# Causal values in two float16 parts, and another order at a row's opening, in a decoder layer on one core

## The chip, the cores and the metric

The kernel runs on one core of a Trainium2 chip. The time is the device time of one execution in microseconds (us). The core has five engines that run their own instruction streams and meet at semaphores: TensorE (PE in the rows; its weight loads PEld), VectorE (DVE), ScalarE (ACT), GpSimd (POOL) and SyncE (SP), which issues the transfers.

## The reference

One decoder layer over x of 2048 tokens by 256: causal self-attention with rotated queries and keys, cross-attention with 16 heads over 1601 context rows, and a quantised feed-forward network. Only the first stage is touched by the change:

```python
def _L0_attn_ref(x, Wq, Wk, Wv):
    Q = jnp.einsum('btd,ed->bte', x, Wq)
    K = jnp.einsum('btd,ed->bte', x, Wk)
    V = jnp.einsum('btd,ed->bte', x, Wv)
    Qr = _rotate(Q, cos, sin)
    Kr = _rotate(K, cos, sin)
    scores = jnp.einsum('bqd,bkd->bqk', Qr, Kr) / jnp.sqrt(jnp.float32(d))
    mask = jnp.tril(jnp.ones((T, T), dtype=bool), k=1)
    scores = jnp.where(mask[None, :, :], scores, -jnp.inf)
    attn = jax.nn.softmax(scores, axis=-1)
    out = jnp.einsum('bqk,bkd->bqd', attn, V)
    return out
...
x = x + _L0_attn_ref(_layernorm(x, axis=-1), L0_attn_Wq, L0_attn_Wk, L0_attn_Wv)
x = x + _L0_xattn_ref(_layernorm(x, axis=-1), ctx_1024, ctx_1024, mask_BxS2_ik0, ...)
x = x + _L0_ffn_ref(_layernorm(x, axis=-1), ...)
```

A query sees the key after it too (`k=1`). Everything is float32, T is 2048 and d is 256.

## The kernel before

The stage `attend` treats the 2048 queries as 16 rows (tiles of 128 queries). For row i the scores against its first (i+1)·128+1 keys are computed (`scores`, lines 1023 to 1027: queries and keys are each held as a high and a low float16 part, and three products of parts are summed, plus a mask, into the four PSUM banks of `s_ps`). VectorE takes the maximum of the row (`row_max`, L856) and makes of it the bias of the exponential (L859); ScalarE takes the exponential into float32 `probs` (L571), with the row's sum beside it. There is one `s_ps`, so the next row's scores wait for the exponential of this row (`probs_ready`).

The probabilities are then needed with keys on partitions. A row's key tiles are taken in groups of up to four: TensorE transposes a group into one of two PSUM tiles `tp` (`transposes`, L1035), ScalarE copies it to SBUF (`probsT`, L579), and TensorE multiplies it with the values (`values`, L1049, two calls of half a group) into `o_ps`, which the row accumulates over all its groups. There are 43 groups with 151 key tiles; rows 0 to 15 open with groups 0, 1, 2, 3, 5, 7, 9, 11, 14, 17, 20, 23, 27, 31, 35 and 39. When a row is through, VectorE divides by the row's sum, adds x (`residual`, L863 and L865) and takes the statistics for the next layernorm (L868, L869). `values` of the next row waits for that (`x1_done`), as `o_ps` is one tile.

Around this, every engine works through a table of other tasks, written by hand in `Plan.write`: for each group g a list `mid[g]`, which stands between the two halves of the previous group's values, and a list `end[g]` behind them. All engines walk the same lists, each with its own part of a task. The tasks are layernorms (ln), turning of activations (turn), projections of queries and keys (qk, ql), values (v), context keys and values (ctx, kv), the units of the cross-attention (un), its key and query features (kh, kf, qt, q, qm) and, from group 14 on, 52 units "max": a product of key and query features (L996) whose maximum VectorE reads (L845). The products of tasks take PSUM banks in turn: four banks up to row 1, three up to row 5, two up to row 9, and then one (bank 4) up to row 15, since the scores grow into the others. A task's first product waits until the bank's previous user has been read (`freed`).

The order around a row's opening (group g, row i) is: TensorE scores(i+1), transposes(g), first half of values(g-1), mid[g], second half, end[g]; VectorE row_max(i+1), residual(i-1) with its statistics, mid[g], end[g]. In the openings from group 14 on the max units stand in end[g] alone.

Two further stages follow, cross-attention and the feed-forward network; they are left as they are.

## Time and profile before

| | |
|---|---|
| Time, median of 3 runs (lowest to highest) | 928.86 us (928.1 to 930.16) |
| Profiled execution, its own time / its span | 930.64 us / 928.8 us |
| Causal stage within the span | 0 to 311.6 us |
| TensorE busy | 827.7 us (89%) |
| VectorE busy | 739.1 us (80%) |
| ScalarE busy | 650.8 us (70%) |
| GpSimd busy | 207.9 us (22%) |
| Value products (L1049) | 302, 391 ns mean |

The span is what the profile shows of one execution; what lies around it makes the execution's own time. A timeline row is: start, duration, engine, line, operation, output <- inputs, count, and in brackets the idle time ahead of it on its engine and who ended it. Pieces of one kind that follow each other are one row. Matmuls overlap, so the distance from one start to the next tells more than a duration.

### The profile page before, as it was taken

How to read it: one execution, taken by the hardware profiler on the slowest of the kernel's cores; microseconds unless marked ns; L12 is line 12 of the kernel's file. 1: busy time of each engine (PE TensorE's matmuls, PEld its weight loads, DVE VectorE, ACT ScalarE, POOL GpSimd, SP SyncE). 2: the span in 40 equal slices, each digit the busy share in tenths (PEclk: the TensorE clock that was granted, in tenths of full speed). 3: DMA queues.
4: the chain of work that ended last, by engine and by line, in shares of the span. 5: the costliest groups of instructions: out<-in, count | busy, mean ns of one | idle time of the engine just before them, and what ended most of it. 6: DMA issues, size and time to landing. Idle time of an engine off the chain costs nothing. (4 is left out here: it accounts for less than half of the span.)

```text
span 928.8 us, 18207 instructions
## 1 busy us (share of the span) xinstructions
PE 827.7 (89%) x7174; PEld 368.7 (40%) x7174; DVE 739.1 (80%) x1398; ACT 650.8 (70%) x1163; POOL 207.9 (22%) x278
## 2 busy tenths in 40 slices
PE   7889788899888889999999999999999998976675
PEld 5545566555555323222323232322232222334454
DVE  5456854655444889999999999999999997649976
ACT  1332542422322699999999999999999999854783
POOL 1260442300000001033133303330101000602652
PEclk9899999999999899999999999999999999989999
DMA  8000000000000200000000000000000000000002
GB/s 292 24 23 1 1 1 1 1 1 1 1 0 1 92 1 2 2 2 2 2 2 2 2 2 2 2 2 1 2 2 2 2 2 2 1 0 1 1 12 80
DMA packets 8995, 13.31 MB, mean 14 GB/s; under 512 B 1037, under 2 KB 7118, under 8 KB 8654
## 3 DMA queue, kind: packets, MB, share of 16 engines
q1 hardware_dynamic: 8910, 12.15, 3.9%
q8 instruction: 57, 0.93, 0.4%
q14 instruction: 28, 0.23, 0.1%
HBM read 9.92 MB, written 2.10 MB: 13 GB/s over the span
## 5 line engine op out<-in xcount | busy, mean ns | idle before, releaser
L1463 ACT ACTIVATE xprobs<-xs_ps 128x512 f32<-128x512 f32 x819 | 436.0, 597 | 26.6 <-PE xs_ps L1593 12.6
L1490 DVE TENSOR_REDUCE part_max<-m_ps 128x1 f32<-128x512 f32 x704 | 426.8, 680 | 12.8 <-PE m_ps L1569 10.9
L1604 PE MATMUL xo_ps<-xprobs,values_sb 128*32 128x256 f32 (+1 forms) x3328 | 268.3, 393 | 12.2 <-ACT outT L1439 6.9
L1593 PE MATMUL xs_ps<-q_feats,key_feats 52*128 52x512 f16 x819 | 245.7, 385 | 5.9 <-ACT xprobs L1463 4.4
L1569 PE MATMUL m_ps<-key_feats,q_feats 50*128 50x512 f16 x704 | 215.6, 384 | 0.0
L1604 PEld LDWEIGHTS xo_ps<-xprobs,values_sb 128*32 128x32 f32 (+1 forms) x3328 | 67.5, 108 | 149.8 <-ACT xprobs L1463 124.3
L1593 PEld LDWEIGHTS xs_ps<-q_feats,key_feats 52*128 52x128 f16 x819 | 54.2, 94 | 177.5 <-ACT xprobs L1463 142.6
L579 ACT ACTIVATE probsT<-tp 128x512 f32<-128x512 f32 (+3 forms) x43 | 23.2, 542 | 107.9 <-PE tp L1035 107.9
L1049 PE MATMUL o_ps<-v_sb,probsT 128*128 128x256 f32 x302 | 79.7, 391 | 3.4 <-DVE x_sb L865 2.3
L1049 PEld LDWEIGHTS o_ps<-v_sb,probsT 128*128 128x128 f32 x302 | 53.8, 193 | 15.8 <-issue 6.3
L1270 POOL TENSOR_TENSOR normal<-out_sb,xtotal_inv 128x256 f32<-128x256 f32 x16 | 9.9, 618 | 211.6 <-DVE xtotal_inv L1280 211.6
L1743 PE MATMUL h_ps<-xT,w1q 128*128 128x512 f16 (+2 forms) x192 | 36.4, 335 | 15.1 <-DVE conv L1887 12.2
L1569 PEld LDWEIGHTS m_ps<-key_feats,q_feats 50*128 50x128 f16 x704 | 46.4, 93 | 3.7 <-DVE part_max L1490 3.6
L845 DVE TENSOR_REDUCE part_max<-aux_ps 128x1 f32<-128x512 f32 x41 | 28.5, 695 | 20.9 <-PE aux_ps L996 20.4
L856 DVE TENSOR_REDUCE neg_row<-s_ps 128x1 f32<-128x129 f32 (+15 forms) x16 | 20.6, 1289 | 29.7 <-PE s_ps L1027 29.7
L1873 POOL TENSOR_TENSOR act_out<-act_out,quant_bc 128x768 f32<-128x768 f32 (+1 forms) x19 | 32.7, 1758 | 40.0 <-ACT quant_bc L1836 40.0
L1367 POOL TENSOR_SCALAR shift<-xneg_max 128x16 f32<-128x16 f32 x15 | 3.0, 203 | 171.0 <-DVE xneg_max L1499 171.0
L1023 PE MATMUL s_ps<-kT_high,qT_high 128*128 128x512 f16 (+4 forms) x86 | 28.9, 339 | 7.1 <-ACT probs L571 4.6
L1823 ACT ACTIVATE conv<-h_ps,cb_sb,cw_scaled 128x768 f32<-128x768 f32 (+1 forms) x24 | 22.0, 915 | 15.3 <-PE h_ps L1743 15.2
L1743 PEld LDWEIGHTS h_ps<-xT,w1q 128*128 128x128 bf16 x192 | 17.7, 104 | 33.9 <-issue 21.5
L1026 PE MATMUL s_ps<-kT_low,qT_high 128*128 128x512 f16 (+4 forms) x86 | 28.7, 339 | 0.0
L1027 PE MATMUL s_ps<-kT_high,qT_low 128*128 128x512 f16 (+4 forms) x86 | 28.4, 339 | 0.0
(287 smaller groups left out, 1095.9 us busy)
## 6 DMA issues: line engine op xcount, KB each, us to landing
out_dram<-x_sb SPq DMA_DIRECT2D x8, 256.0 KB, 2.2
x_sb<-x_dram SPq DMA_DIRECT2D x3, 512.0 KB, 10.3
cos_sb<-cos_dram SPq DMA_DIRECT2D x4, 256.0 KB, 4.8
sin_sb<-sin_dram SPq DMA_DIRECT2D x4, 256.0 KB, 5.3
ctx_sb<-ctx_in_dram SPq DMA_DIRECT2D x1, 1024.0 KB
q_feats<-max_rows SPq DMA_DIRECT2D x64, 2.0 KB
w1f<-w_dram SPq DMA_DIRECT2D x1, 1024.0 KB, 6.2
w2f<-w_dram SPq DMA_DIRECT2D x1, 1024.0 KB, 8.3
```

The lines of the kernel that those rows point to most:

```text
L845: nc.vector.tensor_reduce(part_max[r][:, t, h, c:c + 1], aux("max", n), AX.X, ALU.max).then_inc(cross.max_read, 1)
L1023: nc.tensor.matmul(s_ps[:, cols], q_high[:, c, :], k_high[:, c, cols], start=c == 0, stop=False)
L1026: nc.tensor.matmul(s_ps[:, cols], q_high[:, c, :], k_low[:, c, cols], start=False, stop=False)
L1027: last = nc.tensor.matmul(s_ps[:, cols], q_low[:, c, :], k_high[:, c, cols], start=False, stop=c == CH - 1)
L1049: last = nc.tensor.matmul(o_ps[:, 0:D], probsT[0:k, g % 4, n * P:(n + 1) * P], v_sb[0:k, j, :], start=j == 0, stop=g == THROUGH[i] - 1 and ...
L1463: nc.scalar.activation(probs[n % 2][0:keys, h, :], score_bank(r, k, h)[0:keys, :], ACT.Exp, scale=1.0 / GAIN).then_inc(exps_done, 1)
L1490: nc.vector.tensor_reduce(parts[:, t, h, c:c + 1], bank[:], AX.X, ALU.max).then_inc(max_read, 1)
L1569: last = nc.tensor.matmul(bank[:], q_feats[r % GROUPS][half, h // 2, t * P:(t + 1) * P], key_feats[half, pair, c * BANK:(c + 1) * BANK], s ...
L1593: nc.tensor.matmul(score_bank(r, k, h)[0:keys, :], key_feats[half, (r % GROUPS * HG + h) // 2, k * P:k * P + keys], q_feats[r % GROUPS][ha ...
L1604: last = nc.tensor.matmul(o_ps[h * 32:(h + 1) * 32, cols], values_sb[0:keys, k, g * HG + h, :], probs[n % 2][0:keys, h, cols], start=k == ...
L1743: last = nc.tensor.matmul(h_ps[i % 2][:, lo:hi], w1q[:, c, f * P:(f + 1) * P], xT[part][:, c, a + lo:a + hi], start=c == 0 and part == 0, ...
L1873: nc.gpsimd.tensor_tensor(act_out[:, f, a:e], act_out[:, f, a:e], quant_bc[b % 2][:, 0:e - a], ALU.mult).then_inc(scaled, 1)
```

## The change

Values and transposed probabilities are held as a high float16 part and a low one (what the high part leaves). The products are high·high, high·low and low·high, so three float16 products stand for one float32 product. The high part of the probabilities is ScalarE's copy (now to float16), the low part a subtraction on VectorE (`low_probs`), one for each group. The transposes of group g+2, which overwrite `tp`, and the second half of `values` now wait for it (`tp_parted`). The values' low parts are 8 subtractions more. To keep the parts within float16 the value weights are scaled by a unit (as the query and key weights were), the row's sum is multiplied with it in `residual`, and the exponentials are lifted by a constant (`LIFT`). The first half of `values` is now all products with the high probabilities, and the second half those with the low ones.

At a row's opening TensorE now finishes the previous row's values first, with the mid tasks between, and then does scores(i+1) and transposes(g). VectorE does mid[g], residual(i-1), row_max(i+1), low_probs(g) and then the statistics. In the table, ctx2, ctx3, kv3, kv4, ln3, ln4, ql2 and ql5 move, and the max units stand in the openings' mid[g] too.

```diff
@@ class Plan @@
-        add(-2, "ln0 ln1 ctx0 ctx1 nm0 nm1 ws0 kv0 turn0 turn1 wt0 kv1 wu0 ln2 qk1 kv2 nm2 qk0 ctx2 ctx3 kv3 ql1 v0 ql0 v1 turn2 turn3 kv4")
-        add(-1, "zp0 zp1 kv5 qk3 ln3 ln4")
+        add(-2, "ln0 ln1 ctx0 ctx1 nm0 nm1 ws0 kv0 turn0 turn1 wt0 kv1 wu0 ln2 qk1 kv2 nm2 qk0 kv3 ql1 v0 ql0 v1 ctx2 ctx3 turn2 turn3")
+        add(-1, "zp0 zp1 kv4 kv5 qk3")
...
         for g in range(14, NG):
-            opening = g == first_group(GROUP[g][0])
-            for where in ((self.end,) if opening else (self.mid, self.end)):
+            for where in (self.mid, self.end):
@@ attend: ScalarE, VectorE @@
-                nc.scalar.activation(probsT[:, g % 4, 0:n], tp[g % 2][:, 0:n], ACT.Copy).then_inc(tp_copied, 1)
+                nc.scalar.activation(pT_high[:, g % 4, 0:n], tp[g % 2][:, 0:n], ACT.Copy).then_inc(tp_copied, 1)
...
-                v_steps.then(nc.vector.tensor_tensor(wa_square[:].rearrange("p j c d -> p c j d"), wa_sb[:, :, 0:2, :], wa_sb[:, :, 0:2, :], ALU.mult))
+                v_steps.then(nc.vector.tensor_tensor(wa_square[:].rearrange("p j c d -> p c j d"), wa_sb[:], wa_sb[:], ALU.mult))
...
+                nc.vector.tensor_scalar(wa_sb[:, :, 2, :], wa_sb[:, :, 2, :], part_unit[:, 2:3], None, ALU.mult).then_inc(v_weights, 1)
...
+                    elif kind == "v":
+                        dve.wait_ge(v_copied, n + 1)
+                        nc.vector.tensor_tensor(v_low[:, 2 * n:2 * n + 2, :], aux("v", n).rearrange("p (t d) -> p t d", t=2),
+                                                v_high[:, 2 * n:2 * n + 2, :], ALU.subtract).then_inc(v_parted, 1)
...
+            def low_probs(g):
+                n = len(GROUP[g][1]) * P
+                dve.wait_ge(tp_copied, g + 1)
+                if g >= 4:
+                    dve.wait_ge(pv_done, g - 3)
+                nc.vector.tensor_tensor(pT_low[:, g % 4, 0:n], tp[g % 2][:, 0:n], pT_high[:, g % 4, 0:n], ALU.subtract).then_inc(tp_parted, 1)
...
             for g, (i, tiles) in enumerate(GROUP):
-                if g == first_group(i):
+                opening = g == first_group(i)
+                if not opening:
+                    low_probs(g)
+                tasks(PLAN.mid[g])
+                if opening:
+                    if i:
+                        residual(i - 1)
                     if i + 1 < TILES:
                         row_max(i + 1)
+                    low_probs(g)
                     if i:
-                        residual(i - 1)
-                tasks(PLAN.mid[g])
+                        row_moments(i - 1)
                 tasks(PLAN.end[g])
@@ attend: TensorE @@
                 if g >= 2:
-                    pe.wait_ge(tp_copied, g - 1)
+                    pe.wait_ge(tp_parted, g - 1)
...
+                else:
+                    pe.wait_ge(tp_parted, g + 1)
+                for j in tiles:
                     n = j - tiles[0]
                     k = min(P, width(i) - j * P)
-                    last = nc.tensor.matmul(o_ps[:, 0:D], probsT[0:k, g % 4, n * P:(n + 1) * P], v_sb[0:k, j, :],
-                                            start=j == 0, stop=g == THROUGH[i] - 1 and j == tiles[-1])
...
+                    if half == 0:
+                        nc.tensor.matmul(o_ps[:, 0:D], pT_high[0:k, g % 4, cols], v_high[0:k, j, :], start=j == 0, stop=False)
+                        nc.tensor.matmul(o_ps[:, 0:D], pT_high[0:k, g % 4, cols], v_low[0:k, j, :], start=False, stop=False)
+                    else:
+                        last = nc.tensor.matmul(o_ps[:, 0:D], pT_low[0:k, g % 4, cols], v_high[0:k, j, :],
+                                                start=False, stop=g == THROUGH[i] - 1 and j == tiles[-1])
...
             for g, (i, tiles) in enumerate(GROUP):
-                if g == first_group(i):
-                    pe.wait_ge(probs_ready, i + 1)
-                    if i + 1 < TILES:
-                        scores(i + 1)
-                transposes(g)
+                opening = g == first_group(i)
+                if not opening:
+                    transposes(g)
                 if g:
                     values(g - 1, 0)
                 tasks(PLAN.mid[g])
                 if g:
                     values(g - 1, 1)
+                if opening:
+                    pe.wait_ge(probs_ready, i + 1)
+                    if i + 1 < TILES:
+                        scores(i + 1)
+                    transposes(g)
                 tasks(PLAN.end[g])
```

TensorE at the opening of row 8 (group 14), kernel before, from the end of scores(9) (L1023 to L1027) to the first max unit (L996); L1035 are the transposes, L1049 the value products of group 13:

```order
L1023 MATMUL s_ps<-kT_high,qT_high_93 128x257
L1025 MATMUL s_ps<-causal,ident_b 128x129
L1026 MATMUL s_ps<-kT_low,qT_high_93 128x257
L1027 MATMUL s_ps<-kT_high,qT_low_94 128x257
L1023 MATMUL s_ps<-kT_high,qT_high_93 128x257
L1026 MATMUL s_ps<-kT_low,qT_high_93 128x257
L1027 MATMUL s_ps<-kT_high,qT_low_94 128x257
L1035 MATMUL tp_0<-ident,probs_0_105 128x128 [waits tp2_copied]
L1035 MATMUL tp_0<-ident,probs_0_105 128x128 x3
L1049 MATMUL o_ps<-v_sb,probsT 128x256 [waits v_copied,tp2_copied]
L996 MATMUL aux_ps<-key_feats,q_wide 128x512 [waits wide_ready,kf_copied,feats_read]
```

The same place in the changed kernel, from the key and query features (L982, L1005), which there stood ahead of scores(9), to the first scores (L1048); L1077, L1078 and L1080 are the value products, L1021 the max units:

```order
L982 MATMUL aux_ps<-ident_h,key_tok_127 128x128 [waits mask_done,v_parted,high_ready,low_ready]
L982 MATMUL aux_ps<-ident_h,key_tok_127 128x128 x7
L1005 MATMUL s_ps<-ident_h,q_tok 128x128 [waits v_parted,q_tok_ready]
L1005 MATMUL s_ps<-ident_h,q_tok 128x128 x7
L1077 MATMUL o_ps<-v_high,probsT_high 128x256 [waits feats_full,v_parted,tp2_copied]
L1078 MATMUL o_ps<-v_low,probsT_high 128x256
L1021 MATMUL aux_ps<-key_feats,q_wide 128x512 [waits wide_ready,kf_copied,feats_read]
L1021 MATMUL s_ps<-key_feats,q_wide 128x512 [waits feats_read]
L1080 MATMUL o_ps<-v_high,probsT_low 128x256 [waits tp2_parted]
L1048 MATMUL s_ps<-kT_high,qT_high_93 128x512 [waits qk_low,probs_ready]
```

Two max units, one of which waits for `wide_ready` and `feats_read`, now stand between the value products of group 13, and scores(9) behind them.

VectorE at the opening of row 12 (group 27), kernel before: the maximum of row 13 (L856) with its bias, the residual of row 11 (L863, L865), its statistics, and the read of max units (L845):

```order
L856 TENSOR_REDUCE neg_row<-s_ps 128x1
L859 TENSOR_SCALAR bias<-neg_row,exp_scale 128x1
L863 RECIPROCAL total_inv<-total 128x1
L865 SCALAR_TENSOR_TENSOR x_sb<-o_ps,total_inv,x_sb 128x256
L868 BN_STATS stats<-x_sb 128x6
L869 BN_AGGR meanvar<-stats 128x2
L845 TENSOR_REDUCE part_max_87<-aux_ps 128x1 x2
```

The same place in the changed kernel, where L863 and L866 are maximum and bias, L877 to L880 the residual, L873 is `low_probs` and L852 reads max units:

```order
L877 TENSOR_SCALAR total<-total,part_unit 128x1
L878 RECIPROCAL total_inv<-total 128x1
L880 SCALAR_TENSOR_TENSOR x_sb<-o_ps,total_inv,x_sb 128x256
L863 TENSOR_REDUCE neg_row<-s_ps 128x1
L866 TENSOR_SCALAR bias<-neg_row,exp_scale 128x1
L873 TENSOR_TENSOR probsT_low<-tp_1,probsT_high 128x512
L885 BN_STATS stats<-x_sb 128x6
L886 BN_AGGR meanvar<-stats 128x2
L852 TENSOR_REDUCE part_max_87<-aux_ps 128x1
L873 TENSOR_TENSOR probsT_low<-tp_0,probsT_high 128x512
L852 TENSOR_REDUCE part_max_87<-aux_ps 128x1
```

The residual has moved ahead of the maximum, and a `low_probs` stands between the bias and the statistics.

## Rows read from the trace of the kernel before

**Rows 1.** Windows between openings: length; busy us of PE, PEld, DVE, ACT, POOL; clock.
```profile
40.49:143.67 103.18, 89.43 (x427) 55.01 (x426) 64.73 (x160) 39.18 (x80) 36.43 (x46) 0.97 0.02 6
143.67:166.53 22.86, 20.14 (x127) 14.21 (x125) 8.86 (x17) 6.09 (x11) 10.33 (x11) 1.00 0.00 1
166.53:180.21 13.68, 11.75 (x60) 7.02 (x59) 10.70 (x22) 7.56 (x11) 4.62 (x8) 1.00 0.01 1
199.87:247.41 47.54, 43.70 (x233) 27.36 (x230) 23.87 (x43) 13.88 (x21) 0.00 (x0) 1.00 0.00 1
247.41:271.85 24.44, 20.12 (x101) 12.78 (x99) 10.13 (x17) 6.63 (x8) 0.00 (x0) 1.00 0.00 0
271.85:285.50 13.65, 12.81 (x71) 9.17 (x70) 7.58 (x14) 5.02 (x7) 0.62 (x3) 1.00 0.00 1
285.50:294.77 9.27, 9.12 (x49) 7.32 (x48) 1.26 (x4) 3.66 (x5) 0.00 (x0) 1.00 0.00 1
```

**Rows 2.** Timeline (start, us, instruction): narrow float16 scores; values at the end.
```profile
227.44 0.27 PE L1023 MATMUL s_ps<-kT_high,qT_high 128*128 128x257 f16 x1
...
227.66 0.27 PE L1027 MATMUL s_ps<-kT_high,qT_low 128*128 128x257 f16 x1
...
291.23 3.62 PE L1049 MATMUL o_ps<-v_sb,probsT 128*128 128x256 f32 x16
```

**Rows 3.** Groups of VectorE, shapes apart: busy us, mean ns, idle before.
```profile
L845 DVE TENSOR_REDUCE part_max<-s_ps 128x1 f32<-128x512 f32 x23 | 15.0, 680 | 0.0
...
L723 DVE TENSOR_TENSOR k_f<-s_ps,bx_sb 128x256 f32<-128x256 f32 x9 | 3.8, 419 | 13.7 <-PE s_ps L945 13.7
...
L714 DVE SCALAR_TENSOR_TENSOR turned<-s_ps,part_unit,cos_sb 128x512 f32<-128x512 f32 x4 | 3.0, 748 | 2.8 <-PE s_ps L918 2.8
...
L856 DVE TENSOR_REDUCE neg_row<-s_ps 128x1 f32<-128x2048 f32 x1 | 2.3, 2292 | 4.5 <-PE s_ps L1027 4.5
```

**Rows 4.** Timeline, start of the stage to row 6.
```profile
10.93 1.23 DVE L729 TENSOR_TENSOR wa_square<-wa_sb 128x1024 f32<-128x1024 f32 x1 [2.84 <-DMA wa_sb<-wa_dram]
...
55.35 0.48 PE L1023 MATMUL s_ps<-kT_high,qT_high 128*128 128x385 f16 x1 [2.16 <-ACT probs L571]
...
107.81 0.38 PE L1023 MATMUL s_ps<-kT_high,qT_high 128*128 128x512 f16 x1 [2.05 <-ACT probs L571]
...
108.71 0.35 DVE L780 TENSOR_SCALAR bq_scaled<-bx_sb,q_unit 128x256 f32<-128x256 f32 x1
```

**Rows 5.** Windows around a wait of TensorE, columns as in rows 1.
```profile
26.00:29.00 3.00, 0.11 (x1) 0.14 (x1) 2.74 (x5) 1.26 (x2) 0.18 (x1) 0.82 0.01 3
29.00:35.00 6.00, 6.00 (x11) 3.46 (x12) 1.95 (x4) 0.00 (x0) 3.44 (x4) 0.52 0.28 90
55.30:58.50 3.20, 3.15 (x12) 2.06 (x12) 2.90 (x9) 1.17 (x2) 2.23 (x3) 0.50 0.31 97
```

**Rows 6.** Timeline, opening of row 8.
```profile
163.23 0.38 PE L1023 MATMUL s_ps<-kT_high,qT_high 128*128 128x512 f16 x1 [0.30 <-POOL kT_low L627]
...
164.06 1.80 POOL L650 MEMSET q_wide<- 128x2048 f16 x1
...
165.95 2.06 ACT L557 ACTIVATE q_wide<-s_ps 50x1024 f16<-50x1024 f16 x2 [4.01 <-POOL q_wide L650]
...
168.04 1.02 ACT L558 ACTIVATE q_feats<-s_ps 128x1024 f16<-128x1024 f16 x1
...
169.12 0.39 PE L996 MATMUL aux_ps<-key_feats,q_wide 128*128 128x512 f16 x1 [1.36 <-ACT q_feats L558]
```

**Rows 7.** Timeline, row 11.
```profile
212.59 1.89 DVE L856 TENSOR_REDUCE neg_row<-s_ps 128x1 f32<-128x1665 f32 x1 [3.85 <-PE s_ps L1027]
...
218.11 0.60 PE L1035 MATMUL tp<-ident,probs 128*128 128x128 f32 x4
...
220.81 0.27 PE L1035 MATMUL tp<-ident,probs 128*128 128x128 f32 x1
...
223.17 0.38 PE L1023 MATMUL s_ps<-kT_high,qT_high 128*128 128x512 f16 x1
```

More of the change, by code:

```diff
@@ L6 @@
 from contextlib import ExitStack
+import math
 import numpy as np
@@ L335, in attend @@
         k_parts = [area.place(f"kT_{part}", [P, CH, T], FP16) for part in ("high", "low")]
-        wa_square = over(area.at, "wa_square", [P, 2, CH, D])
-        v_sb = area.place("v_sb", [P, TILES, D])
-        wa_norm = area.place("wa_norm", [P, 2])
-        part_unit = area.place("part_unit", [P, 2])
-        part_back = area.place("part_back", [P, 2])
+        wa_square = over(area.at, "wa_square", [P, 3, CH, D])
+        v_high, v_low = [area.place(f"v_{part}", [P, TILES, D], FP16) for part in ("high", "low")]
+        wa_norm = area.place("wa_norm", [P, 3])
+        part_unit = area.place("part_unit", [P, 3])
+        part_back = area.place("part_back", [P, 3])
         exp_scale = area.place("exp_scale", [P, 1])
         probs = [area.place(f"probs2_{i}", [P, T]) for i in range(2)]
-        probsT = area.place("probsT", [P, 4, BANK])
+        pT_high, pT_low = [area.place(f"probsT_{part}", [P, 4, BANK], FP16) for part in ("high", "low")]
         normed_at = area.at
@@ L451, in freed @@
                 return probs_ready, TILES
-            return {"turn": turn_copied, "wt": norms_read, "v": v_copied, "ctx": ctx_copied, "wq": wsum_read, "pk": peak_read, "kf": kf_copied,
+            return {"turn": turn_copied, "wt": norms_read, "v": v_parted, "ctx": ctx_copied, "wq": wsum_read, "pk": peak_read, "kf": kf_copied,
                     "qt": qt_copied, "feats": cross.feats_read, "rows": cross.rows_read}[kind], n + 1
@@ L904, in tasks @@
                         pe.wait_ge(sums_ready, 1)
-                        nc.tensor.matmul(bank("wt", 0)[:, 0:2], ones_f[:], wa_norm[:], start=True, stop=True).then_inc(norms_full, 1)
+                        nc.tensor.matmul(bank("wt", 0)[:, 0:3], ones_f[:], wa_norm[:], start=True, stop=True).then_inc(norms_full, 1)
                     elif kind == "wq":
```

32 lines of the change are left out of this document (18 added, 14 removed).

## The prediction

> **What bounds the kernel now.** I read the page first (TensorE is busy for 89% of the span, VectorE for 80%), then a table of windows cut where the causal rows open, then the timeline inside the rows. Only the causal stage is changed, so only its 311.6 us of the 928.8 us span can move by more than what its end hands on. The table [rows 1] shows a stage with three characters. From 40.49 to 143.67 us (rows 0 to 6) TensorE works 89 of 103 us, and projections fill the gaps. In row 8 (166.53 to 180.21) VectorE works 10.7 of 13.7 us, because it reads two score maxima of the cross attention per slot. From row 9 on TensorE is nearly full: 43.70 of 47.54 us in rows 10 to 12. A saving on TensorE can therefore be kept only from row 9 on, and only where VectorE, which receives all the new work, doesn't take the place.
>
> **What it saves.** A value tile was one float32 product in two pieces. At the stage's end 16 pieces, or 8 tiles, start at 291.23 [rows 2], and the stage's last window closes at 294.77 [rows 1]: 0.44 us a tile. It becomes three float16 products, each 256 columns wide; a float16 product 257 wide follows the one before by (227.66-227.44)/2 = 0.11 us [rows 2]. Three make 0.33, so a tile saves 0.11 us, and the 151 tiles 16 us. That is the ceiling, reached only if TensorE never waits for what is added.
>
> **What it adds.** Every one of the 43 groups gets a subtraction (low_probs) on VectorE between the copied and the next transposes. The trace has no subtraction of 512 columns with a PSUM source. Below it stands the one of 256 columns, 0.42 us; above it the three-operand form of 512 columns, 0.75 us [rows 3]. I take 0.65, by the near end. 43 of them are some 26 us (a few are shorter) on an engine that has room for them everywhere but in row 8; what counts is what waits behind them. Two more waits come with the order. The values' second half waits for low_probs of its group, and at a row's opening low_probs waits behind the row maximum (L863 ahead of L873 on VectorE). And the products of a row's last group, which in the kernel before ran beside the next row's maximum, now stand ahead of the next row's scores.
>
> **Rows 0 to 6, -3.0 us.** 35 tiles save 3.6. Two layernorm tasks no longer stand ahead of row_max(1); with that the wait of 2.16 us before scores(2) [rows 4], and the slow stretch behind it (granted clock 0.50 over 3.2 us, so 1.6 us lost) [rows 5], can go: -3.8. The squares of the weights cover three matrices instead of two; the product of 1.23 us [rows 4] and the reduction behind it over as many elements grow by half, +1.25, and a scaling of the value weights comes behind them, some +0.6, together +2 with the start of the value projections behind it. In row 6 values' second half waits for a low_probs that is queued behind the chain of small instructions that sets the cross attention's units on VectorE, the last of them at 108.71 [rows 4]; with what is ahead of it I put that wait at 3.7 us; it replaces the one of 2.05 before 107.81 [rows 4]: +1.6. For a clock that drops in these waits I add 0.8; -3.6 - 3.8 + 2 + 1.6 + 0.8 = -3.0. Bounds: -8, if the waits go and none comes, and +2, if the gain is only in the tiles and the waits stay.
>
> **Row 7, +5.0 us.** Here the order decides. Before, scores(9) stood ahead of the first cross-attention maximum on TensorE, and ran from 163.2 to 166.5 while GpSimd cleared q_wide and ScalarE copied it and q_feats; the first maximum then waited only 1.36 us, until 169.12 [rows 6]. Now that maximum is one of the opening's middle tasks and stands ahead of scores(9). The chain that it waits for (kT_low, clearing 164.06 to 165.86, two copies to 168.01, q_feats to 169.06) [rows 6] hangs on ScalarE and GpSimd, whose orders are the same. It ended 25.4 us after row 7's first transposes (143.67); with the faster tiles ahead of it I put it at 24.1. TensorE is at the maximum 17.4 after them (before: 163.2-143.67 = 19.5 at the scores, less 1.0 for 9 tiles and 1.1 of waits for tiles ahead). So it stands for 6.7 us, and the scores (3.3 us) and 0.5 for two maxima follow: row 8's transposes come 27.9 after row 7's, not 22.86 [rows 1]. Bounds: -2 if the chain ends 7 us earlier, +7 if it ends no earlier than now.
>
> **The clock behind that wait, +2.0 us.** After 3.0 us in which TensorE worked 0.11, the granted clock was 0.52 over the next 6 us [rows 5]; after waits of 1.4 and 2.05 us elsewhere it stayed. A stretch of 6.7 us is longer than any of these, so the scores behind it (3.3 us) run at the lower level, at most +3.3; I take 2.0. The Trainium skill ("TensorE: Matmul & The Clock Gate", "HAM oscillation — how this bites in real kernels") says that waits between bursts of products put the array back to half clock, each time anew. By it the shorter openings of rows 10 to 13 could pay as well; here the 2.05 us wait without a drop speaks against that, and it is a rival below.
>
> **Row 8, +3.0 us.** VectorE had 10.70 us of work in 13.68 and stood 2.98 [rows 1]. Now 12 instead of 10 maxima (0.68 each [rows 3], +1.36) and three low_probs (4, 4 and 2 tiles, 1.65) come: 13.71 + 2.98 = 16.7. Bounds: 0 if the standing time takes them all, +4 if low_probs is 0.75 and each hands its time on.
>
> **Row 9, 0.** 11 tiles save 1.2, the last group's products outside the maximum's shadow cost about that.
>
> **Rows 10 to 12, +1.7 each, +5.1.** Row 11 as the pattern [rows 7]. From the next row's maximum (212.59) to the third transposes (218.11) it took 5.52. Now low_probs and the row's statistics stand between that maximum and the first cross maximum's read, which frees the one bank that these have here; and the third transposes wait for low_probs: 5.72. The middle group took 2.70 (218.11 to 220.81), set by two cross maxima in turn on that bank, and low_probs goes between them: 2.89. From the last transposes to the next scores 2.36 (220.81 to 223.17): now all halves of two groups and three maxima on one bank, 3.6. Sum +1.63. Bounds: -1.3 (12 tiles' saving kept, no wait) and +3.
>
> **Rows 13 to 15, -7.6 us.** The maxima are spread over openings' middles too, so that they are out by group 33 instead of 38. Row 13 took 24.44 us, with other tasks in it; half of its groups lose their maxima: -0.85. Row 14 took 13.65 [rows 1]. Now it has transposes and values alone, and one wait: the first group's second half needs low_probs behind the maximum of 2.29 us [rows 3], 0.2 us after the transposes, so 0.2 + 2.29 + 0.2 + 0.65 = 3.3. Then 0.43 for that half, two transposes of 0.43 and three groups of 1.29, with 0.1 of hand-overs: 8.57, -5.1. Row 15 took 9.27, and has 16 tiles of 0.33, four transposes and 0.5 of a first wait: 7.5, -1.7. Bounds -10 and -3.
>
> **Sum.** -3.0 + 5.0 + 2.0 + 3.0 + 0 + 5.1 - 7.6 = +4.5. The profiled execution took 930.64 us (1.84 of it around the span), so 935.1; the median of the runs is 928.86, 1.78 lower, so 933.4 us.
>
> **The rivals.** (1) Faster. Place: the first cross maximum in row 8's opening. If ScalarE and GpSimd, which see the values' work end earlier, finish q_feats 6 us earlier, the +5.0 and +2.0 go, and the sum is -2.5; with the early rows at -6 it is -5.5: 923 to 926. For it: ScalarE stood 4.01 us before the q_wide copies [rows 6], so the chain's last part hangs on GpSimd, and that engine is 22% busy. Against it: GpSimd's clearing is directly behind kT_low, with no gap that could shrink. With every wait hidden the ceiling of 16 us gives 912.7; nothing in row 8 speaks for that. Chance 0.29. (2) Slower than the forecast and than before: half clock at every opening. Place: between the first values of a row and the first maximum's read in rows 10 to 13, where TensorE will stand 2.1 to 2.5 us in my order of events. If each drops the clock, 3.2 us at half cost 1.6, four times 6.4: 939.8. For it: 2.16 us before 55.35 were followed by 0.50; against it: 2.05 us before 107.81 left no such stretch [rows 4, 5]. [...] Chance 0.14. (3) Gain and loss cancel: row 7 costs half of what I say (2.5, clock 1) and the early rows give 4: 929. Chance 0.13, within 0.2% (1.9 us, about what a measurement of this kernel tells from no change). That the change doesn't do what it says is not among them: the order of instructions shows it.
>
> **How the numbers follow.** The forecast has 0.44 for itself and spans 931 to 937. Range: the rival (2) is held to 941, of rival (1) the part down to 921: 921 to 941. Faster takes rival (1), 0.29 and a little of the low end of (3): 0.30. Same: 0.13. Slower: forecast and rival (2), less the forecast's low end: 0.57.
>
> **What will show it.** TensorE stands for about 6.7 us in row 8's opening, released by ScalarE's q_feats copy, with a granted clock near 0.5 behind it; value tiles of 0.33 us; low_probs of 0.65; rows 10 to 12 each some 1.7 us longer and no cross maxima in row 14. Wrong would be: no wait there, low_probs near 0.4, or rows 10 to 12 shorter than before. Everything behind the causal stage should keep its 617 us.

## The result, and the profile after

The changed kernel takes 954.22 us (951.09 to 955.78, 4 runs) against 928.58 us: 1.0269 of the time before, 95% interval 1.024 to 1.0298. It is slower, as forecast, but by 25.6 us and not by 4.5; the range had ended at 941.

The profiled execution is the fastest of them, 951.09 us, with a span of 949.3 us. It is 20.5 us slower than the profiled execution of the kernel before (930.64), so the traces hold 20.5 of the 25.6 us; the other 5 us are the distance of these two executions from their medians. The page, where TensorE was 89% busy before and VectorE 80%; the groups are the first value product and low_probs (columns: busy us, mean ns, idle ahead):

```profile
PE 823.4 (87%) x7325; PEld 357.8 (38%) x7325; DVE 773.2 (81%) x1466; ACT 651.3 (69%) x1163; POOL 208.5 (22%) x278
...
L1077 PE MATMUL o_ps<-v_high,probsT_high 128*128 128x256 f16 x151 | 38.6, 287 | 1.7 <-ACT probsT_high L581 0.9
...
L873 DVE TENSOR_TENSOR probsT_low<-tp,probsT_high 128x512 f16<-128x512 f32 (+3 forms) x43 | 26.7, 621 | 11.2 <-ACT probsT_high L581 10.8
```

Windows between the openings after the change, columns as in [rows 1] (the first begins at the first row maximum; then row 7, row 8, rows 10 to 12, 13, 14 and 15). The last two meet where row 14's values are through. In [rows 1] 285.50 is that place too; row 15's first transposes stood at 283.05 there:

```profile
37.53:147.49 109.96, 93.16 (x474) 54.57 (x474) 75.30 (x185) 40.76 (x82) 38.18 (x48) 0.94 0.02 6
147.49:179.04 31.55, 21.30 (x132) 13.31 (x130) 13.00 (x24) 9.45 (x14) 13.32 (x16) 0.84 0.00 1
179.04:198.04 19.00, 15.19 (x74) 7.56 (x73) 13.70 (x28) 4.47 (x7) 0.00 (x0) 0.82 0.00 0
217.62:271.25 53.63, 42.33 (x272) 25.11 (x268) 32.38 (x60) 14.20 (x21) 0.00 (x0) 0.97 0.00 1
271.25:296.65 25.40, 20.05 (x122) 12.88 (x121) 10.82 (x21) 6.63 (x8) 0.62 (x3) 0.93 0.00 1
296.65:305.60 8.95, 7.64 (x65) 6.03 (x63) 5.98 (x10) 4.32 (x6) 0.00 (x0) 1.00 0.01 2
305.60:313.60 8.00, 7.75 (x69) 6.47 (x68) 4.05 (x9) 4.15 (x6) 0.00 (x0) 1.00 0.00 1
```

Set against [rows 1] this gives each term of the sum:

| | forecast | measured |
|---|---|---|
| rows 0 to 6 (row 7 opens at 147.49, before 143.67) | -3.0 | +3.8 |
| row 7 with the clock behind its wait | +7.0 | +8.7 |
| row 8 | +3.0 | +5.3 |
| row 9 | 0 | -0.1 |
| rows 10 to 12 | +5.1 | +6.1 |
| rows 13 to 15 | -7.6 | -4.9 |
| causal stage | +4.5 | +18.9 |

In the new order a row's last value group lies ahead of the next opening, and in the old one behind it; so four value tiles of row 6 (1.3 us) are counted in row 6 after and were counted in row 7 before. The sum of the terms doesn't depend on this.

The unchanged stages behind it took 1.6 us longer in this execution. The same 18.9 us can be split by what TensorE did up to the start of the last residual (294.95 us before, 313.86 after). Adding up windows of 1 us, I call lost what it worked at a lower clock (busy time times one minus the granted clock), and work what is left when idle and lost time are taken off:

| kernel | stage's end | idle | lost | work | ratio to before (95% interval) |
|---|---|---|---|---|---|
| before | 294.95 | 38.2 | 6.0 | 250.8 | 1 |
| lists_only | 288.30 | 34.0 | 3.4 | 250.9 | 0.9978 (0.9947 to 1.0009) |
| lists_again, the same kernel | 293.53 | 35.1 | 8.4 | 250.1 | 0.9971 (0.9949 to 0.9993) |
| three_products | 292.0 | 43.8 | 11.5 | 236.7 | 0.9941 (0.9919 to 0.9964) |
| no_value_parts | 298.23 | 47.1 | 14.5 | 236.6 | 0.9991 (0.997 to 1.0013) |
| old_order_no_low | 294.38 | 52.0 | 5.7 | 236.7 | 1.0035 (1.0013 to 1.0056) |
| parts_old_order | 305.16 | 55.2 | 12.7 | 237.3 | 1.0144 (1.0102 to 1.0186) |
| after | 313.86 | 60.8 | 16.3 | 236.8 | 1.0269 (1.024 to 1.0298) |

The rows between are the experiments below, each with one part more than the row above it. TensorE's work did fall by 14 us. With the cheaper products alone (three_products against the two rows above it) idle time took back 9 to 10 of them, and each added part brought more of it. The lost column swings by 5 us between two executions of one kernel (lists_only and lists_again), so the steps are read from the ratios and the idle column.

### The profile page after: what moved, and what is told of

Read it like the earlier page. It is cut to its first block and busy times, and to the rows that moved or that the text cites. A ratio compares the mean times of both kernels' runs of the same rounds, so it can differ in the third digit from the quotient of the medians.

```text
span 949.3 us, 18613 instructions
## 1 busy us (share of the span) xinstructions
PE 823.4 (87%) x7325; PEld 357.8 (38%) x7325; DVE 773.2 (81%) x1466; ACT 651.3 (69%) x1163; POOL 208.5 (22%) x278
## 5 line engine op out<-in xcount | busy, mean ns | idle before, releaser
L581 ACT ACTIVATE probsT_high<-tp 128x512 f16<-128x512 f32 (+3 forms) x43 | 23.1, 543 | 137.6 <-PE tp L1060 137.4
L863 DVE TENSOR_REDUCE neg_row<-s_ps 128x1 f32<-128x129 f32 (+15 forms) x16 | 20.6, 1290 | 32.8 <-PE s_ps L1052 32.8
L852 DVE TENSOR_REDUCE part_max<-aux_ps 128x1 f32<-128x512 f32 x39 | 26.8, 688 | 17.8 <-PE aux_ps L1021 17.1
L1077 PE MATMUL o_ps<-v_high,probsT_high 128*128 128x256 f16 x151 | 38.6, 287 | 1.7 <-ACT probsT_high L581 0.9
L1078 PE MATMUL o_ps<-v_low,probsT_high 128*128 128x256 f16 x151 | 38.3, 285 | 0.0
L873 DVE TENSOR_TENSOR probsT_low<-tp,probsT_high 128x512 f16<-128x512 f32 (+3 forms) x43 | 26.7, 621 | 11.2 <-ACT probsT_high L581 10.8
L1021 PE MATMUL aux_ps<-key_feats,q_wide 128*128 128x512 f16 x36 | 15.0, 418 | 22.7 <-DVE part_max L852 13.0
L1048 PE MATMUL s_ps<-kT_high,qT_high 128*128 128x512 f16 (+4 forms) x86 | 30.8, 360 | 1.7 <-ACT probs L573 1.7
L1777 PEld LDWEIGHTS h_ps<-xT,w1q 128*128 128x128 bf16 x192 | 17.4, 102 | 34.5 <-issue 21.5
```

The lines of the kernel that those rows point to most:

```text
L852: nc.vector.tensor_reduce(part_max[r][:, t, h, c:c + 1], aux("max", n), AX.X, ALU.max).then_inc(cross.max_read, 1)
L1048: nc.tensor.matmul(s_ps[:, cols], q_high[:, c, :], k_high[:, c, cols], start=c == 0, stop=False)
L1077: nc.tensor.matmul(o_ps[:, 0:D], pT_high[0:k, g % 4, cols], v_high[0:k, j, :], start=j == 0, stop=False)
L1078: nc.tensor.matmul(o_ps[:, 0:D], pT_high[0:k, g % 4, cols], v_low[0:k, j, :], start=False, stop=False)
L1777: last = nc.tensor.matmul(h_ps[i % 2][:, lo:hi], w1q[:, c, f * P:(f + 1) * P], xT[part][:, c, a + lo:a + hi], start=c == 0 and part == 0, ...
```

## The experiments

My theory after the first look (A) was that the loss sits in the waits at a row's opening; rivals put it on low_probs (B), the moved lists (C), the order by itself (D).

**parts_old_order**: the changed kernel with the order at openings and the max units of the kernel before.

```diff
@@ class Plan @@
-            for where in (self.mid, self.end):
+            opening = g == first_group(GROUP[g][0])
+            for where in ((self.end,) if opening else (self.mid, self.end)):
@@ VectorE @@
-                tasks(PLAN.mid[g])
-                if opening:
+                if g == first_group(i):
+                    if i + 1 < TILES:
+                        row_max(i + 1)
                     if i:
                         residual(i - 1)
-                    if i + 1 < TILES:
-                        row_max(i + 1)
-                    low_probs(g)
-                    if i:
-                        row_moments(i - 1)
+                low_probs(g)
+                if g == first_group(i) and i:
+                    row_moments(i - 1)
+                tasks(PLAN.mid[g])
                 tasks(PLAN.end[g])
@@ TensorE @@
-                opening = g == first_group(i)
-                if not opening:
-                    transposes(g)
+                if g == first_group(i):
+                    pe.wait_ge(probs_ready, i + 1)
+                    if i + 1 < TILES:
+                        scores(i + 1)
+                transposes(g)
...
-                if opening:
-                    pe.wait_ge(probs_ready, i + 1)
-                    if i + 1 < TILES:
-                        scores(i + 1)
-                    transposes(g)
```

> The changed kernel with the kernel before's order at a row's opening on TensorE and VectorE (scores and transposes first, maximum ahead of the residual; low_probs behind the residual) and its places for the max units; the float16 parts and the moved lists stay. Theory A (the loss sits where TensorE waits at an opening, above all for the q_feats copy in row 8, and in the slow clock behind such waits): the order gives all of it back, and the value tiles' saving of up to 16 us shows: 920 to 928 us. Rival B (low_probs on VectorE is what costs, by its time and the waits for it): 940 us or more. Rival C (the moved lists in rows 0 to 6 cost): some 4 us above A, 925 to 935.

Measured: 945.16 us, 1.0144 (1.0102 to 1.0186). A and C miss, and B's range holds: the float16 parts, together with the moved lists, cost 13 us, although they take 14 us of work off TensorE. Whether it is low_probs, as B has it, is asked below.

**order_no_parts**: the kernel before with the new order, units and lists, and the old float32 values. The loops over GROUP, the unit rule and the lists are those of the section on the change, without low_probs.

> The kernel before with all of the change but the float16 parts: the new order at openings on both engines, the max units in the openings' middle, the moved lists; values stay one float32 product and there is no low_probs. Theory A: the opening's waits are the same, and the value tiles are 0.11 us longer: 950 us or more, with TensorE standing about 6 us for q_feats in row 8. Rival B: without low_probs the loss goes, 925 to 935.

Measured: 940.55 us, 1.01 (1.0052 to 1.0148), between the two. Order (with its units) and parts cost separately, and about the same. Row 7, from one row maximum to the next, in this kernel and in lists_only (below), which has the old order:

```profile
142.17:172.75 30.58, 22.05 (x122) 14.08 (x121) 10.01 (x19) 9.45 (x14) 12.82 (x16) 0.89 0.00 1
```

```profile
136.07:158.93 22.86, 20.15 (x126) 14.22 (x125) 8.82 (x16) 6.29 (x11) 10.46 (x11) 1.00 0.00 1
```

7.7 of the 11.6 us between these two at the stage's end are row 7, with 8.5 us idle where there were 2.7; rows 8 to 15 together are 2 us shorter with the new order. The other 6.1 us lie ahead of row 7: idle time is the same there (18.6 and 18.4), but the lower clock took 6.2 us and not 1.7, and row 6's last four tiles now count there. In the second trace of the lists the lower clock took 3.4, so part of the 6.1 is chance. The wait for q_feats is the price of the order that all traces of it show, as forecast.

**after_old_units**: the changed kernel without max units in an opening's middle (the unit rule of the kernel before).

```diff
-            for where in (self.mid, self.end):
+            opening = g == first_group(GROUP[g][0])
+            for where in ((self.end,) if opening else (self.mid, self.end)):
```

> The changed kernel with no max units in an opening's middle, as in the kernel before. Theory A: scores(9) run ahead of the wait for q_feats, row 7 gets back 8 us or so; the openings of rows 9 to 13 lose their waits for a bank and the slow clock behind them, some 6; rows 13 and 14 pay some 4 for units that end later: 940 to 946 us. Rival D (the waits come from the order alone, as the last group's products now stand ahead of the scores and not beside the maximum): under 4 us back, 948 or more.

Measured: 951.74 us, 1.0219 (1.0172 to 1.0266); the interval overlaps that of the changed kernel. Row 7, then rows 13 to 15 with it, and those rows in the changed kernel:

```profile
151.77:175.49 23.72, 19.40 (x129) 13.19 (x128) 11.71 (x22) 6.23 (x11) 8.74 (x10) 0.93 0.00 1
265.37:315.62 50.25, 40.33 (x262) 27.46 (x262) 26.09 (x48) 15.31 (x20) 0.62 (x3) 0.90 0.00 1
```

```profile
271.45:313.86 42.41, 35.49 (x254) 25.29 (x254) 20.85 (x41) 15.10 (x20) 0.62 (x3) 0.96 0.00 1
```

Row 7 gets back 7.8 us, as A said. But the units now end later, and rows 13 to 15 give it all back: 50.25 against 42.41, and 2.8 us of that difference are the lower clock. A's sum was wrong in two sizes: 7.8 us are handed on and not 4, and rows 8 to 12 together got 2.3 us shorter, where A had some 6 for the openings of rows 9 to 13. Rows 0 to 6, which this edit leaves as they are, took 4.1 us longer in this execution, 3.1 of them by the lower clock.

**after_old_lists**: the changed kernel with the lists of the kernel before.

```diff
+        add(-2, "... kv2 nm2 qk0 ctx2 ctx3 kv3 ql1 v0 ql0 v1 turn2 turn3 kv4")
+        add(-1, "zp0 zp1 kv5 qk3 ln3 ln4")
...
```

> The changed kernel with the kernel before's task lists (ctx2, ctx3, kv3, kv4, ln3, ln4, ql2, ql5 back in place). Rival C: rows 0 to 6 become some 4 us shorter, 948 to 950. Theory A: the lists are not what costs there, and the old ones bring back the wait of exp(1) of some 2 us with its slow stretch: 953 to 958.

Measured: 952.32 us, 1.0232 (1.0184 to 1.028), not told apart from the changed kernel. The 4 us of C don't show in the trace either: row 7 opens at 146.36 us, 1.1 ahead of the changed kernel. The medians alone would leave room for them.

**after_no_low** and **old_order_no_low**: without low_probs, in the new order and in the old one. The third product reads the high part.

```diff
-                    low_probs(g)
...
-                    pe.wait_ge(tp_parted, g - 1)
+                    pe.wait_ge(tp_copied, g - 1)
...
-                else:
-                    pe.wait_ge(tp_parted, g + 1)
...
-                        last = nc.tensor.matmul(o_ps[:, 0:D], pT_low[0:k, g % 4, cols], v_high[0:k, j, :],
+                        last = nc.tensor.matmul(o_ps[:, 0:D], pT_high[0:k, g % 4, cols], v_high[0:k, j, :],
```

> The changed kernel without low_probs: the third product of each tile reads the high probabilities instead of the low ones, so the low part of the probabilities is left out; TensorE's work is the same, VectorE loses 43 subtractions and TensorE the waits for them. Theory E (the two parts of the change cost separately: the order by its waits in row 8's opening, the float16 parts by low_probs on VectorE, and each dip of the clock behind a wait is on top): the parts' share goes and their saving shows, 930 to 938 us, with the wait for q_feats in row 8 still there. Rival F (the parts cost by something else: the values' own low parts, the weight sums, the shorter products): 945 or more.

> The float16 parts in the kernel before's order, without low_probs (the low part of the probabilities is left out, the third product reads the high part). Theory E: 945 less the 15 us that low_probs costs and the saving of the tiles where TensorE is full: 918 to 928 us, at or under the kernel before. Rival F: 938 or more.

Measured: 941.12 us, 1.0103 (1.0065 to 1.014), and 935.43 us, 1.0035 (1.0013 to 1.0056). Low_probs costs 1.1% in the old order (1.0144 to 1.0035) and 1.7% in the new one. Both times lie between the ranges of E and F: low_probs costs, as E has it, but without it and in the old order TensorE's 14 us still don't show. Rows 10 and 11, with and without low_probs:

```profile
207.53:237.04 29.51, 25.32 (x176) 15.46 (x175) 18.01 (x34) 7.19 (x11) 0.00 (x0) 1.00 0.00 1
```

```profile
201.00:229.26 28.26, 25.32 (x176) 15.46 (x176) 14.61 (x26) 7.20 (x11) 0.00 (x0) 1.00 0.00 1
```

The difference of 1.25 us is about two durations of low_probs (0.68 each) of the seven in these two rows. And 28.26 is longer than the kernel before's 27.93 (200.05 to 227.98).

**after_fill** and **after_fill_wide**: TensorE kept at work in the waits.

```diff
+                if g == 14 or (14 < g < 35 and g == first_group(i) + 1):
+                    for n in range(50 if g == 14 else 14):
+                        nc.tensor.matmul(o_ps[:, 0:64], ident[0:64, :], ident[0:64, 64:128], start=False, stop=False)
```

```diff
+                        nc.tensor.matmul(o_ps[:, 0:D], pT_high[:, (g - 2) % 4, 0:P], v_high[:, 0, :], start=False, stop=False)
```

> The changed kernel with TensorE kept at work in its waits: products with a zero operand, added to the row's accumulator, 50 ahead of the first max unit in row 8's opening (some 5 us) and 14 (some 1.5 us) ahead of the middle units of the second group in rows 9 to 14. The waits stay, and what follows them runs at the full clock if the idle time is what lowers it: row 8's scores(9) take 3.3 us again and not 5.6, and the dips near 186, 192, 236 and 277 us go: 4 to 8 us less than the changed kernel, 945 to 949. If the lower clock has another cause than the idle time, no gain or a loss by the filling: 953 or more.

> The changed kernel with TensorE kept at work in the same waits as in after_fill, but by full 128x128 by 256 float16 products (the first tile's, added again to the accumulator, so the output is that many times off): 50 ahead of row 8's first max unit, 14 ahead of the middle units of the second group of rows 9 to 14. If idle time lowers the clock, the granted clock stays 1.0 behind the wait and scores(9) takes 3.3 us; row 7 to row 8's opening is then some 28.5 us and not 31.5. The small products of after_fill were no test, since TensorE's clock was at half while they ran.

The first, 973.97 us, 1.0451 (1.0394 to 1.0508), doesn't answer the question: its filling took far longer than the wait, and the granted clock fell while it ran (0.56 over these 100 pieces; where it stayed at 1.00, 28 took 3.33 us):

```profile
170.34 19.34 PE L1099 MATMUL o_ps<-ident 64*128 64x64 f32 x100
```

The second (950.35 us, one run) fills row 8's wait and no more. Its windows of the filled wait and of what follows, and the same places in the changed kernel (last columns: clock, DMA):

```profile
165.71:171.34 5.63, 5.63 (x51) 4.81 (x50) 0.00 (x0) 2.74 (x3) 4.05 (x5) 1.00 0.02 3
171.71:175.78 4.07, 4.07 (x23) 2.05 (x24) 2.06 (x5) 0.89 (x1) 3.10 (x5) 1.00 0.00 0
```

```profile
166.16:172.09 5.93, 0.00 (x1) 0.00 (x1) 0.00 (x0) 3.11 (x4) 3.99 (x5) 0.65 0.00 0
172.09:178.09 6.00, 6.00 (x15) 1.87 (x16) 2.06 (x5) 0.89 (x1) 3.96 (x6) 0.50 0.01 3
```

The wait is as long, but scores(9) behind it run at the full clock, and row 7 is 28.7 us and not 31.55. The three other traces with this wait and no filling (order_no_parts, after_old_lists and after_no_low, 5.22 to 5.94 us) have 0.52 over the 6 us behind it. So the idle time lowers the clock here, and 2.9 us of row 7 are that.

**lists_only**, and **lists_again** with more rounds: the kernel before with the moved lists alone.

```diff
+        add(-1, "zp0 zp1 kv4 kv5 qk3")
+        add(0, "ql3 qk2 kv6 kv7 zk0 zk1 ln3")
...
```

> The kernel before with the moved task lists alone (ctx2, ctx3, kv3, kv4, ln3, ln4, ql2, ql5). Where order, units and lists changed without the parts, rows 0 to 6 were 4 us ahead of the kernel before. If that is the lists' doing (they take the wait of exp(1) away), 922 to 926 us; if it is the order's doing, 928 or more.

> lists_only once more, against the kernel before in more rounds: the stage's end came 6.6 us earlier in its trace, while the unchanged stages behind took 7 us longer, with more of their time at the lower clock. If that was chance, the ratio lies under 0.998 and its interval under 1; if the later stages always take it back, it stays at 1.000.

Measured: 931.1 us, 0.9978, and 928.79 us, 0.9971 (0.9949 to 0.9993). The lists save idle time (38.2 to 34 or 35 us) and bring 0.2 to 0.3%; it is the only kernel here with the whole computation that beats the kernel before. The 6.6 us in the first trace were for the most part luck with the clock (3.4 us lost, then 8.4): in the second the stage ends 1.4 us ahead.

**three_products** and, with short reads of the max units, **lists_short_max** and **three_products_short_max**.

Against old_order_no_low, three_products leaves out:

```diff
-                    elif kind == "v":
-                        dve.wait_ge(v_copied, n + 1)
-                        nc.vector.tensor_tensor(v_low[:, 2 * n:2 * n + 2, :], aux("v", n).rearrange("p (t d) -> p t d", t=2),
-                                                v_high[:, 2 * n:2 * n + 2, :], ALU.subtract).then_inc(v_parted, 1)
...
-                nc.vector.tensor_scalar(wa_sb[:, :, 2, :], wa_sb[:, :, 2, :], part_unit[:, 2:3], None, ALU.mult).then_inc(v_weights, 1)
...
-                        pe.wait_ge(v_weights, 1)
```

The short reads:

```diff
-                            nc.vector.tensor_reduce(part_max[r][:, t, h, c:c + 1], aux("max", n), AX.X, ALU.max).then_inc(cross.max_read, 1)
+                            nc.vector.tensor_reduce(part_max[r][:, t, h, c:c + 1], aux("max", n)[:, 0:64], AX.X, ALU.max).then_inc(cross.max_read, 1)
```

> The moved lists, the kernel before's order and max units, and of the parts only that each value tile is three float16 products (of the high parts alone): no low_probs, no low parts of the values, no third weight square, no scaling; those parts of the numbers are left out. Set beside lists_only it shows what the cheaper products bring. Theory G (rows 9 to 13 are paced by the read and release of the one bank of the max units, not by TensorE, so the saved time becomes idle there; only row 14's end and the rows whose tasks TensorE bounds gain): the stage's end 2 to 6 us ahead of lists_only's 288.3, rows 10 to 13 as long as before. Theory H (TensorE bounds from row 9 on, as the prediction read it): 12 to 16 us ahead, rows 10 to 13 each 1.3 to 1.6 us shorter. Set beside old_order_no_low (stage's end 294.4) it shows what the values' preparation costs: some 8 us in rows 0 to 7 if the added weight square, scaling and low parts do it.

> lists_only, but VectorE reads only 64 of each max unit's 512 columns (the rest of the maximum is left out), some 0.5 us less for each. Theory G: rows 8 to 13 shrink by much of 6 to 8 units times 0.5 us each until TensorE bounds. Theory H: they keep their length.

> three_products with the same short reads. With the max units out of the way TensorE should bound by both theories, so G expects here what it denied above: rows 10 to 13 each 1 to 1.6 us shorter than in lists_short_max. If they are as long, something else paces them.

Measured: 927.13 us, 0.9941 (0.9919 to 0.9964); one run each of 917.1 and 909.43 us. Rows 10 and 11 (25 tiles), in the order lists_only, three_products, lists_short_max, three_products_short_max:

```profile
193.41:221.33 27.92, 27.63 (x149) 17.54 (x148) 14.17 (x24) 7.20 (x11) 0.00 (x0) 1.00 0.00 1
```

```profile
198.31:226.08 27.77, 25.33 (x176) 15.48 (x176) 14.18 (x25) 7.19 (x11) 0.00 (x0) 1.00 0.00 1
```

```profile
194.63:221.68 27.05, 26.97 (x149) 18.06 (x148) 9.51 (x24) 7.20 (x11) 0.00 (x0) 1.00 0.00 1
```

```profile
192.02:216.99 24.97, 24.56 (x176) 15.55 (x176) 9.51 (x25) 7.20 (x11) 0.00 (x0) 1.00 0.00 1
```

For these rows this settles G against H. TensorE's first column falls by 2.3 us from the first kernel to the second, but the rows only by 0.15. With the reads of the max units cut short, the same change of products brings 2.08 of the 2.7 us that 25 tiles save. With the full reads, rows 10 and 11 are paced by the max units: product, read, release of one bank. The float32 products filled the gaps of that chain and made TensorE look like the bound. The two limits lie close together: TensorE's own work takes 27.0 us (the third line), the chain 27.8 (the second). G's number for the stage's end missed: 292.0, not 2 to 6 us ahead of 288.3, with 11.5 us lost to the lower clock where the first trace of the lists lost 3.4.

**no_value_parts**: old_order_no_low without the values' low parts, weight work kept.

```diff
-            return {"turn": turn_copied, "wt": norms_read, "v": v_parted, "ctx": ctx_copied, "wq": wsum_read, "pk": peak_read, "kf": kf_copied,
+            return {"turn": turn_copied, "wt": norms_read, "v": v_copied, "ctx": ctx_copied, "wq": wsum_read, "pk": peak_read, "kf": kf_copied,
...
-                    elif kind == "v":
-                        dve.wait_ge(v_copied, n + 1)
-                        nc.vector.tensor_tensor(v_low[:, 2 * n:2 * n + 2, :], aux("v", n).rearrange("p (t d) -> p t d", t=2),
-                                                v_high[:, 2 * n:2 * n + 2, :], ALU.subtract).then_inc(v_parted, 1)
```

> old_order_no_low without the low parts of the values (left out; their products read the high part, and a value task's bank is free after ScalarE's copy, as before); the third weight square, its sum and the scaling stay. Between three_products (927) and old_order_no_low (935) lie 8 us of preparation. If the weight work at the start does it: 934 or so. If the low parts and the later release of the banks do it: 928 or so, with rows 5 to 7 some 5 us shorter.

Measured: 930.29 us, 0.9991 (0.997 to 1.0013), between the two: 0.5% for the third weight square, its sum and the scaling, 0.4% for the low parts. The idle column agrees: 43.8, 47.1, 52.0.

**lists_units**: lists_only with max units in the openings' middle.

```diff
-            opening = g == first_group(GROUP[g][0])
-            for where in ((self.end,) if opening else (self.mid, self.end)):
+            for where in (self.mid, self.end):
```

> The moved lists and the max units in the openings' middle too, with the kernel before's order and float32 values. In the changed kernel row 14 was 4.6 us shorter without max units; the price of the earlier ones falls on rows 8 to 13. By the reading that each unit costs its bank cycle wherever it stands, the sum is that of lists_only within 2 us, 929 to 932. If the openings have room for units beside the row maximum: 924 to 928.

Measured: 941.4 us, 1.0123 (1.0085 to 1.016); both readings missed. Rows 10 and 11, to be set beside the 27.92 above:

```profile
199.26:232.12 32.86, 29.02 (x151) 19.27 (x150) 15.56 (x26) 7.20 (x11) 0.00 (x0) 0.95 0.00 1
```

In the old order such a unit stands ahead of the second half of the values, and its read waits on VectorE behind the maximum of up to 2 us; in row 10's opening TensorE then stands 1.79 us for that read. This is 2 to 3 us a row, of which 0.9 are the lower clock. With the new order as well (order_no_parts) the kernel is no slower than with the units alone, 1.01 against 1.0123, so the order does not add its own price to theirs. The new order alone, with float32 values and without these units, was not run.

## Why the prediction was wrong, point by point

The causal stage missed its sum by 14.4 us. Of these 6.8 are the term of rows 0 to 6, 2.7 that of rows 13 to 15, 2.3 row 8, 1.7 row 7 with its clock, and 1.0 rows 10 to 12.

**The bound from row 9 on: wrong.** I read TensorE's 43.70 of 47.54 busy us in rows 10 to 12 as a full engine and wrote that a saving can be kept only from there on. lists_only, three_products and their short reads show the opposite: those rows keep their length when TensorE's work falls. The idle column rises by 8.7 to 9.8 us with the cheaper products alone. The terms of the sum for these rows did not use this reading: I had followed one row's chain instant by instant, and +5.1 for the three came out near (measured 6.1). What hung on it was the ceiling of 16 us. The subtraction of tiles at 0.11 us in the early rows failed too, as told next.

**Rows 0 to 6: forecast -3.0, measured +3.8, the term that missed most.** Split like the table, the forecast was +1.4 idle (-2.2 for the wait before scores(2), +2 for the weights, +1.6 for low_probs), -0.8 for the lower clock and -3.6 of work. Measured up to row 7's opening: idle 26.3 us for 22.1 before (+4.2), lost 6.8 for 6.0 (+0.8), work 114.4 for 115.6 (-1.2). Three steps failed.

First, the values' low parts: I had put the later release of their banks at nothing. Idle time up to row 7's opening is 22.7 us in no_value_parts and 27.1 in old_order_no_low, which adds them; one of the added waits is a second one for `v_low`, where no_value_parts waits once (1.32 us, for the copy). What makes up the rest of the 4.4 us was not separated. The changed kernel has both waits:

```profile
34.60 0.63 PE L925 MATMUL s_ps<-ident,normed 128*128 128x128 f32 x4 [1.34 <-DVE v_low L802]
...
36.47 0.63 PE L925 MATMUL s_ps<-ident,normed 128*128 128x128 f32 x4 [1.23 <-DVE v_low L802]
```

The weights were sized right at their place: the first row maximum comes 2.4 us later in no_value_parts than in three_products (37.43 and 35.04), for +2. In the whole time the two together cost 0.9%, nearly 9 us, in part later and by the clock.

Second, the tiles' -3.6 was subtracted from rows whose waits were not TensorE's. In three_products the work up to row 7's opening falls by 2.3 to 2.9 us against the two traces of the lists, and yet the row opens 3.6 to 5.6 us later, with more idle and more lost time. Of the 2.4 us of work that the changed kernel did not save here, 1.3 are the four tiles of row 6 that now count ahead of the opening.

Third, the clock. The wait of exp(1) before scores(2) [rows 4] did go, and the slow stretches at 29 and 55 us with it [rows 5]. But up to row 7 there are four such stretches where the kernel before had three, so the lower clock took 6.8 us and not 6.0. The wait for low_probs in row 6 came as forecast, 3.5 us for 3.7:

```profile
109.56 0.53 PE L1080 MATMUL o_ps<-v_high,probsT_low 128*128 128x256 f16 x2 [3.49 <-DVE probsT_low L873]
```

**Row 7 and its clock: right in place, a little small.** The chain in row 8's opening, after:

```profile
167.03 1.80 POOL L652 MEMSET q_wide<- 128x2048 f16 x1
...
168.93 2.06 ACT L559 ACTIVATE q_wide<-s_ps 50x1024 f16<-50x1024 f16 x2 [4.01 <-POOL q_wide L652]
...
171.01 1.02 ACT L560 ACTIVATE q_feats<-s_ps 128x1024 f16<-128x1024 f16 x1
...
172.09 0.61 PE L1021 MATMUL aux_ps<-key_feats,q_wide 128*128 128x512 f16 x1 [5.93 <-ACT q_feats L560]
...
173.38 0.61 PE L1048 MATMUL s_ps<-kT_high,qT_high 128*128 128x512 f16 x1
```

In [rows 6] that wait was 1.36; now 5.93 (forecast 6.7). q_feats ends 24.5 us after row 7's transposes (forecast 24.1), and TensorE is there after 18.7 us and not 17.4, as the waits on the way did not shrink. Behind it the clock is 0.50 for 6.00 us, 3.0 lost where I took 2.0. The rule of the Trainium skill that I had weighed ("TensorE: Matmul & The Clock Gate", "HAM oscillation — how this bites in real kernels": waits between bursts put the array back to half clock) agrees with this wait, and after_fill_wide shows that the idle time is the cause. Shorter waits in the same trace, of 2.07 and 2.33 us, had 1.00 behind them.

**Row 8: +5.3 for +3.0.** Its shape was right (VectorE 13.70 us busy, 13.7 forecast), but two dips of the clock are in it (0.82 over 19 us). In the middle of an opening the bank is released late: the maximum, bias, low_probs and the row's statistics stand ahead of the read:

```profile
180.90 0.68 DVE L873 TENSOR_TENSOR probsT_low<-tp,probsT_high 128x512 f16<-128x512 f32 x1
...
182.17 0.69 DVE L852 TENSOR_REDUCE part_max<-aux_ps 128x1 f32<-128x512 f32 x1
...
182.91 0.39 PE L1021 MATMUL aux_ps<-key_feats,q_wide 128*128 128x512 f16 x1 [1.53 <-DVE part_max L852]
```

**Low_probs** took 0.68 us of 0.65 forecast for 512 columns; the value tile 0.33.

**Rows 13 to 15: -4.9 for -7.6.** Row 14 has no max units and -4.7 for -5.1, row 15 -1.3 for -1.7, near the terms. Row 13 is +1.0 and not -0.85, with one dip. The 13.65 and 9.27 of [rows 1] do not meet at row 15's opening, as I took them to, but where row 14's values end; as the new order puts row 15's opening there, the two terms still compare.

**Rival (2)**, half clock at the openings, came true in part: two of rows 10 to 13 had a dip behind such a wait. Up to the last residual TensorE lost 16.3 us to the lower clock, 10.2 more than before. That is over half of the 18.9, and I had given 2.8 to it, less the 1.6 that I took off in rows 0 to 6. Rival (1) failed at its place: the chain to q_feats ended 24.5 us after row 7's transposes, not 18.

## What to carry to other kernels

An engine that is busy 90% of a stretch need not bound it: ask what the stretch would be if its work fell, by following one bank or one semaphore through a full cycle, before a saving is entered in the sum. A cheaper operation that moves work to the engine which releases the banks can cost more than it saves. And a new wait on TensorE costs its own length and can cost a slower clock behind it.

## What the runs showed of the hardware

A wait of the same length is followed by the lower clock in one execution and not in another. In the unchanged feed-forward stage TensorE waits 2.97 us at the same instruction in lists_only and in the kernel before:

```profile
862.51 1.54 PE L1763 MATMUL t_ps<-ident,spread 128*128 128x128 f32 x6 [2.97 <-DVE spread L1905]
```

```profile
866.15 0.88 PE L1763 MATMUL t_ps<-ident,spread 128*128 128x128 f32 x6 [2.97 <-DVE spread L1905]
```

The 6 us behind each wait (clock in the third column from the end) show 0.50 in the first and 1.00 in the second:

```profile
862.51:868.51 6.00, 6.00 (x22) 4.06 (x23) 2.46 (x3) 2.53 (x3) 3.53 (x2) 0.50 0.00 1
```

```profile
866.15:872.15 6.00, 4.83 (x35) 3.54 (x36) 4.98 (x6) 3.68 (x5) 4.20 (x3) 1.00 0.02 4
```

In the changed kernel a wait of 2.33 us (before 151.32) left the clock alone and one of 1.93 (before 236.25) did not. So the length of such a wait alone does not decide, which is how rival (2) had weighed 2.16 us against 2.05. The untouched stages behind the last residual took 633.9 us in the kernel before, 641.0 in lists_only and 634.5 in the second trace of that same kernel. What decides it was not tried and stays open; it is why the small steps above are read from several runs and not from one trace.
